# Reordering the first tile's setup on GpSimd and VectorE, and removing identity products on TensorE

### What is the reference?

```python
def xattn(Q, K, V):                      # 4 x 512 tokens, 16 heads of 8
    Q_, K_, V_ = Qr @ Wq + bq, Kr @ Wk + bk, Vr @ Wv + bv
    scores = einsum('blhk,blgk->blhg', Q_, K_) / sqrt(64)
    out = einsum('blhg,blgv->blhv', softmax(scores), V_)
    return out.reshape(B, L, H * 64) @ Wo + bo

x = x + xattn(layernorm(x), ctx, ctx)
gate, index = top_k(softmax(layernorm(x) @ router_w), 2)
x = x + sum_k gate_k * ((v_k * gelu(g_k)) @ (w1 * s1)[index_k])
```

### What does the change do?

GpSimd runs the first group's power after the table `dest` and ahead of four other tables. VectorE takes the second group's statistics ahead of `q_proj` instead of behind it, and waits for five of GpSimd's constants there instead of all 17; the wait for all moves to the output projection. On TensorE one `keep_warm(6)` becomes `keep_warm(2)` and one `keep_warm(4)` goes.

```diff
-        POOL_SET, EPS_SET = 17, 8
+        POOL_SET, MASK_SET, EPS_SET = 17, 5, 8
 # GpSimd
+                def first_rstd(g):
+                    at = slice(g * G, g * G + G)
+                    pool.wait_ge(ln1_mv, g * G + G)
+                    pool.tensor_tensor(vtmp[:, at], mv[:, at, 1], eps[:, at], ALU.add).then_inc(ln1_eps, 1)
+                    pool.wait_ge(ln1_eps, g + 1)
+                    pool.tensor_tensor(rstd[:, at], vtmp[:, at], minus_half[:, at], ALU.pow).then_inc(ln1_rstd, 1)
+                    pool.wait_ge(ln1_rstd, g + 1)
+                    pool.tensor_tensor(vtmp[:, at], mv[:, at, 0], rstd[:, at], ALU.mult).then_inc(ln1_centre, 1)
+                    pool.wait_ge(ln1_centre, g + 1)
+                    pool.tensor_tensor(shift[:, at], ones[:, at], vtmp[:, at], ALU.subtract).then_inc(ln1_shift, 1)
                 built(pool.iota(dest[:, :, :], ...
+                first_rstd(0)
                 built(pool.iota(tile_edges[:, :, :], ...
                 built(pool.iota(tile_no[:, :, :], ...
                 built(pool.memset(pad_rows[:, :, :], 0.0))
                 built(pool.iota(pad_rows[:, :, P].bitcast(I32), ...
-                for g in range(NG):
-                    if g == 1:
-                        for n in range(SPARE):
-                            spare_tile(n)
-                    ... (the same four operations)
+                for n in range(SPARE):
+                    spare_tile(n)
+                for g in range(1, NG):
+                    first_rstd(g)
 # TensorE
-                keep_warm(6)
+                keep_warm(2)
                 pe.wait_ge(setup_dve, 1)
                 nc.tensor.matmul(bank[1][:, 0:HD + 1], qT_rep..., kT[:, :], ...)
                 nc.tensor.matmul(bank[1][:, 16:17 + HD], bq_rep[:, :], kT[:, :], ...).then_inc(setup_pe, 1)
-                keep_warm(4)
                 pe.wait_ge(setup_dve, 2)
 # VectorE
+                statistics(1)
                 dve.wait_ge(setup_pe, 2)
-                dve.wait_ge(pool_set, POOL_SET)
+                dve.wait_ge(pool_set, MASK_SET)
                 small(v.tensor_tensor(q_proj[:, :, :], ..., head_mask..., ALU.mult))
                 v.scalar_tensor_tensor(q_proj[:, :, :], ..., ALU.mult, ALU.add).then_inc(setup_dve, 1)
-                for n in range(1, 2):
-                    statistics(n)
                 def output_projection():
                     dve.wait_ge(setup_pe, 4)
+                    dve.wait_ge(pool_set, POOL_SET)
```

### What did one profiled run look like?

How to read it: one execution, slowest core, us unless ns; L and a number is a source line. 1 busy time by engine, 2 the same in 40 slices (tenths; PEclk the granted TensorE clock), 3 DMA queues, 4 the chain that set the end, 5 groups by cost and what they waited for, 6 DMA issues and landing times.

```text
span 278.0 us, 6414 instructions
## 1 busy us (share of the span) xinstructions
PE 238.5 (86%) x1883; PEld 223.6 (80%) x1884; DVE 179.3 (64%) x475; ACT 119.4 (43%) x297; POOL 152.8 (55%) x160
## 2 busy tenths in 40 slices
PE   7998999979997999797996984999999999999500
PEld 7877878868886888696895974999999999999500
DVE  3899599886998789969174472455555555545216
ACT  2342422464545464325485252355555554544000
POOL 7966439754789868886444645444533332433300
PEclk9997999999999999979799799899999999999955
DMA  5969999996000000001200102222221111000058
GB/s 148 300 123 428 307 320 377 379 379 218 1 19 10 31 20 22 29 31 40 59 31 29 40 32 67 78 57 59 58 61 42 43 54 40 27 11 26 3 179 274
DMA packets 25518, 30.94 MB, mean 111 GB/s; under 512 B 2652, under 2 KB 16896, under 8 KB 25362
## 3 DMA queue, kind: packets, MB, share of 16 engines
q1 hardware_dynamic: 21708, 25.28, 29.1%
q0 software_dynamic: 2528, 4.77, 5.4%
q10 hardware_dynamic: 1254, 0.55, 0.7%
HBM read 16.26 MB, written 14.79 MB: 112 GB/s over the span
## 4 chain that ended last, share of the span: by engine, by line
PE 59%; DMA 10%; POOL 9%; DVE 8%; ACT 6%; issue 6%; SPq 1%; DVEq 0%; POOLq 0%; ACTq 0%
PE bank L976 22%; PE bank L995 11%; PE bank L899 8%; PE bank L856 7%; POOL routed L540 5%; POOL pv L318 4%; DMA routed<-rows,pos 3%; DVE qk L1114 3%; DMA x_sb<-in_x_dram 2%; DMA pv<-expert_out 2%; PE bank L865 2%; ACT xn L600 2%; PE bank L907 2%; PE bank L909 2%; DMA expert_out<-yo,xs 2%
## 5 line engine op out<-in xcount | busy, mean ns | idle before, releaser
L561 POOL DMA_INDIRECT expert_out<-yo,xs x39 | 38.7, 992 | 58.3 <-DVE yo L1325 36.3
L318 POOL TENSOR_TENSOR pv<-probs,ctx_sb 128x1408 f32<-128x1408 f32 (+1 forms) x16 | 45.9, 2870 | 23.2 <-DVE probs L1168 18.3
L540 POOL DMA_INDIRECT routed<-rows,pos x32 | 35.2, 1099 | 21.8 <-DMA routed<-rows,pos 8.8
L1316 DVE TENSOR_TENSOR hid<-bank,act_sb 128x512 f32<-128x512 f32 x39 | 27.0, 691 | 29.2 <-PE bank L976 21.9
L995 PE MATMUL bank<-w_sb,hid 128*128 x312 | 42.9, 282 | 2.7 <-DVE yo L1325 2.7
L976 PE MATMUL bank<-xsT,g_tile 128*128 128x128 f32 x312 | 42.5, 280 | 1.1 <-issue 1.1
L976 PE MATMUL bank<-xsT,v_tile 128*128 128x128 f32 x312 | 42.0, 278 | 0.0
L995 PEld LDWEIGHTS bank<-w_sb,hid 128*128 128x128 f32 x312 | 39.2, 197 | 3.2 <-issue 3.1
L976 PEld LDWEIGHTS bank<-xsT,g_tile 128*128 128x128 f32 x312 | 39.0, 196 | 1.4 <-issue 1.3
L976 PEld LDWEIGHTS bank<-xsT,v_tile 128*128 128x128 f32 x312 | 38.8, 195 | 0.0
L1114 DVE TENSOR_TENSOR qk<-bank,ctx_ig 128x2048 f32<-128x2048 f32 x16 | 36.5, 2285 | 2.1 <-ACT ctx_ig L585 2.1
(11 more groups left out here) (171 smaller groups left out, 330.2 us busy)
## 6 DMA issues: line engine op xcount, KB each, us to landing
routed<-pad_rows SPq DMA_DIRECT2D x4, 2080.0 KB, 20.2
xs<-routed SPq DMA_DIRECT2D x39, 65.0 KB, 1.8
g_sb<-in_L_ffn_w_dram SPq DMA_DIRECT2D x1, 2048.0 KB, 11.2
g_scale<-in_L_ffn_s_dram SPq DMA_DIRECT2D x1, 2048.0 KB, 15.8
v_sb<-in_L_ffn_wv_dram SPq DMA_DIRECT2D x1, 2048.0 KB, 27.8
pv<-expert_out SPq DMA_DIRECT2D x3, 512.0 KB, 5.0
x_sb<-in_x_dram SPq DMA_DIRECT2D x4, 256.0 KB, 6.3
ctx_sb<-in_ctx_dram SPq DMA_DIRECT2D x4, 256.0 KB, 7.0
```

The source lines that it names most:

```text
L318: return eng.tensor_tensor(pv[:, b, g0:g1, :, :], probs[:, b, :, g0:g1].rearrange("p h g -> p g h").unsqueeze(3).to_broadcast([P, many, H, ...
L540: pool.indirect_dma_start(out=routed[:, :], out_offset=bass.IndirectOffsetOnAxis(ap=pos[:, m % TOP, m // TOP:m // TOP + 1], axis=0), in_=r ...
L561: pool.indirect_dma_start(out=expert_out[:, :], out_offset=bass.IndirectOffsetOnAxis(ap=xs_i[:, t % XB, P:P + 1], axis=0), in_=yo[:, t % X ...
L1316: v.tensor_tensor(hid[:, c % 2, :], bank[3 + c % 2][:, :], act_sb[:, c % 2, :], ALU.mult).then_inc(hid_ready, 1)
```

### How fast was the old version?

| | us |
|---|---|
| median of 3 executions | 277.65 |
| lowest, highest | 277.48, 283.81 |
| profiled execution: its own time | 279.88 |
| profiled execution: span | 278.0 |
| TensorE products busy in the span | 238.5 (86%) |
| VectorE busy | 179.3 (64%) |
| GpSimd busy | 152.8 (55%) |
| ScalarE busy | 119.4 (43%) |

### What was expected?

The prediction took VectorE to bound the opening, until TensorE takes over. From 277.65 us, plus 1.2 us on the path for the later query-key product and 0.2 us net for the clock, it gave 279.0 us, range 277.2 to 280.6.

### Did it help?

The kernel now needs 1.5% more time.

| | before | after |
|---|---|---|
| median (lowest to highest), us | 281.03 (277.48 to 284.24) | 283.76 (282.55 to 292.07) |
| executions | 10 | 10 |
| profiled execution: its own time, us | 279.88 | 285.49 |
| profiled execution: span, us | 278.0 | 283.6 |
| TensorE products busy, us | 238.5 | 242.9 |

The kernel became slower: ratio 1.0147, 95% interval 1.0094 to 1.0199, about 4.1 us; the medians of all ten executions lie 2.73 us apart. One kernel's times spread over 4 us and more, and the ratios leave out executions far above a kernel's fastest; where that decides a number, the medians of all executions are given too.

What follows compares the result with a forecast made beforehand.

Steps and rivals of the forecast that it cites:

- the term for the clock: TensorE without the eight identity products: the granted clock may fall earlier than 24 to 26 us; counted 0.2 us net.
- a cold opening: TensorE's opening at a lower clock once the identity products are out: would add up to 1 us.
- the later cold stretch: The stretch at 24 to 26 us with granted clock 0.50: may shrink by as much, up to 1 us.
- The order of VectorE: Opening: second group's statistics still end near 10.57 us, `q_proj` follows, query-key product begins near 11.8 us: plus 1.2 us.
- Its own terms: Opening path: 0.65 us for `q_proj`, 0.49 us for the first query product, about 0.1 us hand-over on either side.
- The eight products in TensorE's idle time: Identity products removed from TensorE's opening: they lay in idle time and kept the engine active.
- GpSimd's earlier power: Opening: ScalarE's first normalised tile, at 8.25 us, starts sooner; little use, since the query product waits for `q_proj`.
- The rival for the other side: Second x group lands by about 8 us in most executions; VectorE's 0.54 us wait goes; kernel takes 277.1 us.

Runs made afterwards that it cites:

- the run with the clock held up: The changed kernel with the eight identity products put back and eight more in TensorE's wait for `q_proj`, against the kernel before: median 281.05 us, ratio 1.0123.

### Why was the prediction wrong?

The prediction was 279.0 us with 277.2 to 280.6; the kernel took 283.76 us, 1.47% above the kernel before (0.94 to 1.99%). Of the 4.76 us between the two, 3.38 us is the starting point: the prediction counted from 277.65 us, the median of three executions, and the ten of this comparison have 281.03. The rest is the change itself, forecast at 1.35 us and measured at 2.73 us by the medians, 4.1 us by the ratio.

**The main cause is TensorE's clock in the opening.** The changed kernel lost eight identity products and gained an idle wait of TensorE for `q_proj`. In one of its profiles TensorE had not sped up at all by that wait, in another it had and was slow behind it; in both the products with the output weights (`wo_sb`, 16 instructions) took 3.60 us instead of 1.96 and the first 16 transposes 3.62 and 3.37 instead of 1.91, and the steady stage, the evenly repeating work on one tile after the other, began 3.10 and 2.76 us late. With the eight products put back, eight more in the wait and the new order kept, these were 1.96 and 1.91 us again, the steady stage began 0.42 us earlier than in the kernel before, and the time fell from 285.08 to 281.05 us on one chip. The kernel before took 280.47 us there: by the medians this is 4.03 of 4.61 us, by the ratios (1.0218 to 1.0123) a smaller part.

**The step that failed is the term for the clock.** The prediction said that a cold opening would add up to 1 us, that the later cold stretch may shrink by as much, and counted 0.2 us net. The direction of both was right. The first was mis-sized: at the third query-key product the changed kernel was 4.75 us late, of which the order explains 1.2 to 1.5 us (as the run with the clock held up shows) and the clock the other 3.3 to 3.5 us. The second was also more than 1 us: 4.75 us had become 3.10 us at the steady tile, so 1.65 us came back. Net 1.6 to 1.9 us, not 0.2. What the first 30 us cost was not the end of it: the tile that began at 95.95 us began 6.13 us late, and the spans end 5.6 us apart. The slow products mattered because they moved the path: before, VectorE was on it through the opening and TensorE's transposes finished in its shadow; at half speed VectorE's first maximum of the scores waited 2.15 us for TensorE. A doubled duration was priced as if the slack would stay.

**The order of VectorE: right in its own price, incomplete in its effect.** The prediction put the query-key product near 11.8 us, 1.2 us late, since the statistics wait for the same transfer either way and `q_proj` comes behind them. Its own terms (0.65 and 0.49 us, and 0.1 us of hand-over twice) add up to 1.34 us. With the clock held up the product began at 11.80 us, 1.23 us late; as the transfer landed some 0.2 us earlier in that execution, the price lies between 1.23 and 1.45 us, and that it fell on 11.80 is in part luck. What was not seen is that the same wait leaves TensorE idle from 10 to 11 us, and that this is enough for a slow opening: with the order changed and all eight products kept in place, the `wo_sb` products took 3.11 us and the steady stage began 1.60 us late (the time, 1.26% longer with an interval of -0.48 to 3.01%, decides nothing). The products taken out alone gave 3.60 us, 1.69 us late, and a time 0.72% longer (0.07 to 1.36%). Undoing one part alone thus left the opening slow.

**The eight products in TensorE's idle time.** That they cost nothing was right, and that they kept the engine active too: with them taken out alone the first product of the small weights began 0.24 us earlier (7.34 us), but the query-key product at 10.56 us as before. That is their use: time saved on an idle engine was worth nothing, and what was lost sat up to 15 us further on.

**GpSimd's earlier power: right.** With its part alone the first normalised tile began 1.24 us earlier, which moved the time by nothing that can be told from the spread (0.9985 to 1.0125 of before).

**The rival for the other side,** that the second group of x lands by about 8 us, did not come: it landed between 8.8 and 9.4 us in every trace.

**Still open.** In the changed kernel's first profile two later sets of transposes, at 62 and 94 us, also ran slow (2.98 and 2.96 us instead of 1.75), which the prediction did not have; one of them came again in a second profile. With identity products in TensorE's waits there both were fast, and the time no shorter (2.2% above before). And with the clock held up in the opening the kernel was still 1.2% above before by the ratio, 0.2% by the medians of all executions, with a trace that is ahead of before at 96 us and, by 0.48 us, at the expert tiles. Where that rest is lost was not tried: the profile of the kernel before is of an execution of 279.88 us, and what its fastest (277.48 us) do differently is in no trace. Nor is it settled how a late steady stage reaches the end: 1.60 us late with the order alone, the transfer ahead of the expert tiles was on time again (169.78 against 169.80 us).

### What carries over to other kernels?

Before products that only keep TensorE busy are taken out, or a wait is moved to where TensorE has nothing to do, double the durations of the matmuls that follow and see whether they still end in another engine's shadow; the cost is read there, not where the products stood. A reorder that puts a setup step behind a transfer has two prices, its own delay and the idle time that it gives the engine behind it. To tell them apart, run the new order once with that idle time filled.

### What did the runs show of the hardware?

The granted-clock column can read 1.00 at the start of a trace while TensorE is slow: 1.00 through the first 20 us of the changed kernel's first profile, while the first transposes took 3.62 us against 1.91; in its second profile, where they took 3.37 us, the column shows 0.50, 1.2 GHz. The Trainium skill (TensorE: Matmul & The Clock Gate, Seeing it yourself) says that the clock events in traces have been seen to be unreliable on this chip and should be cross-checked. This trace agrees. Durations of equal instructions are that check.

The engine began slow and sped up under the identity products, 234 ns each from 1.68 us and 133 ns each from 6.04 us in the kernel before. By the Trainium skill (TensorE: Matmul & The Clock Gate, What's actually happening) the default state is the throttled one and activity releases it. These durations agree; in the changed kernel's first profile the engine was still slow after the same first eighteen instructions, 265 ns each at 8.56 us.

The same wait does not always lose the clock. Ahead of the transposes at about 60 us TensorE was idle 1.83 us in the kernel before and 1.84 us in the changed one; before, the clock stayed at 1.00 and the transposes took 1.75 us on the chain, after the change 2.98 us. Of the seven traces in which this wait was not filled, all with 1.83 or 1.84 us, the transposes behind it took 1.75 us in five and 2.98 and 3.21 us in the two of the changed kernel.
